# A transformer layer on eight cores: the first modulation split by channel tile, with the first projection interleaved

## The chip, the cores and the metric

The kernel runs on the 8 cores of one Trainium2 chip. Each core works on two of the sixteen batch elements and reads all weights; the cores exchange nothing. The metric is the device time of the slowest core, in microseconds (us), lower is better.

## The reference

One layer of a transformer with modulation by a condition `c` (adaptive layer norm), an attention and a feed-forward network with routed low-rank experts. What matters here is the beginning:

```python
# x: (16, 256, 256) batch, tokens, channels; c: (16, 256); wmod: (256, 6*256)
mod = (_silu(L0_c) @ L0_wmod).reshape(L0_c.shape[0], 6, 1, -1)
sa, ca, ga, sb, cb, gb = (mod[:, 0], mod[:, 1], mod[:, 2], mod[:, 3], mod[:, 4], mod[:, 5])
...
h = _layernorm(x, axis=-1) * (1 + ca) + sa
x = x + ga * _L0_attn_ref(h, L0_attn_w_qkv, L0_attn_w_o)   # 16 heads of 128
h = _layernorm(x, axis=-1) * (1 + cb) + sb
x = x + gb * _L0_ffn_ref(h, ...)
```

So `sa` and `ca`, the first two rows of the modulation, are needed before anything of the attention can be projected; the other four rows are needed much later.

## The kernel before

**Layout.** A core holds its 512 tokens (NB = 2 batch elements of 256) by channel: the 256 channels are KT = 2 tiles of 128 partitions, k=0 and k=1, and an operand such as `h_hi` is [128, 2, 512]. Matrix products are in three passes: each float32 operand is split into a rounded part (`_hi`) and the rest (`_lo`), and the product is hi x hi, hi x lo and lo x hi. ScalarE makes `_hi` of the weights by a cast, GpSimd `_lo` by a subtraction; of `h`, VectorE makes `_lo`. Plain float32 matmuls (warm-up and modulation, not the transposes) appear as two records each in the trace.

**Order.** There is no scheduler: each engine's program is written out by hand, runs in that order, and waits on semaphores. The program is a prologue, 24 steps of attention (eight for a head with both batch elements, sixteen for a head and one element), and a feed-forward part. In step i, TensorE computes the scores of head i and in between projects q and k of the next head (`project`).

**The prologue.** SyncE issues the loads on one queue: x in two transfers, `mod_first` (the weights of `sa` and `ca`), the q/k weights of head 0, then, after it has waited for the second x transfer, the v/o weights of head 0, head 1, `mod_rest`, and so on. VectorE takes the statistics of the tokens (four tiles of 128), GpSimd the power -1/2, VectorE normalises a tile at a time (line 1081). TensorE keeps itself busy with matmuls of ones (`warm_up`), transposes the normalised tiles into PSUM (`turn_tokens`, L484), computes the first modulation into `ps_v` (`first_modulation`, L475) and projects head 0 (`project_first`, L500 and L506). VectorE copies the modulation into `modT` (L1088, L1089). Then ScalarE modulates channel tile k=0 (`modulate`, L868) and VectorE k=1 (L1095): first into `h_hi`, rounded, then again into PSUM (`ps_s`) in float32, and VectorE subtracts the two for `h_lo` (L1102). The order of ScalarE is:

```python
split_hi(("qk", 0))                      # cast of head 0's q/k weights, L860
modulate(0, h_hi_by_k, h_hi_ready)       # k=0, two batch elements, L868
split_hi(("vo", 0))
modulate(0, xnT, h32_ready)
...
nc.scalar.activation(table_probe[:], minus_half[:, 0:QT], ACT.Exp)   # L970, loads the table of Exp
split_pair_hi(0, 0)                      # pair_hi<-ps_q, L889
split_pair_hi(0, 1)                      # pair_hi<-ps_k
split_hi(("qk", 1))                      # cast of head 1's q/k weights
```

`pair_hi` holds q and k of a head, rounded; `ps_q` takes q and k of batch element 0, `ps_k` those of element 1. `project(1)` waits until GpSimd has made `qk_lo` of head 1 (L1454), which comes behind that cast.

Of the kernel before, what the change touches and what calls it, by code (L numbers as in the profile page):

```python
# [9 lines left out]
ALU = mybir.AluOpType  # L10
# [132 lines left out]
class Memory:  # L143
# [11 lines left out]
    def sem(self, name):  # L155
        return self.ctx.enter_context(self.nc.semaphore(name))
# [21 lines left out]
def layer_kernel(nc, x_tok, x_chan, c_chan, mod_first, mod_rest, heads, ffn, router_w, out):  # L178
    with ExitStack() as ctx:
# [55 lines left out]
        h32_room = start.sb("h32_room", [P, KT, TOK])  # L235
        w_first = start.sb("mod_first_sb", [P, KT, 2 * D])
        w_rest = start.sb("mod_rest_sb", [P, KT, 4 * D])
# [67 lines left out]
        c_chan_loaded = sem("c_chan_loaded")  # L305
        mod_first_loaded, mod_rest_loaded = sem("mod_first_loaded"), sem("mod_rest_loaded")
        first_qk_loaded = sem("first_qk_loaded")
# [105 lines left out]
        def _(sp):  # L413
            def load_chunk(n):


                if BEFORE[n] is not None:
                    kind, c = CHUNKS[BEFORE[n]]
                    if kind == "ffn":
                        chunk_is_there(sp, c)  # L420
                    else:
                        sp.wait_ge(w_lo_ready, POOL_AT["vo", c] + 1)
                elif SLOT[n] >= RAW:
                    sp.wait_ge(*((xnT_ready, NB * QT), (h_lo_ready[0], NB), (mod_ready, 1))[SLOT[n] - RAW])
# [12 lines left out]
            load_chunk(0)  # L437
# [16 lines left out]
        def _(pe):  # L454
# [14 lines left out]

            def first_modulation():  # L470

                for n in range(2 * KT):
                    for k in range(KT):
                        moving = silu_c[:, k, :].unsqueeze(1).broadcast_to([P, P // NB, NB])
                        last = nc.tensor.matmul(ps_v[:, n * P:(n + 1) * P].rearrange("p (r b) -> p r b", b=NB), w_first[:, k, n * P:(n + 1) * P], moving,  # L475
                                                start=(k == 0), stop=(k == KT - 1))
                last.then_inc(mod_ready, 1)
# [9 lines left out]

            def project_first():

                w = [slice(n * DH, (n + 1) * DH) for n in range(2 * KT)]  # L490
                pe.wait_ge(w_hi_ready, AT["qk", 0] + 1)
                for part in (qk_hi, qk_lo):
                    if part is qk_lo:
                        pe.wait_ge(w_lo_ready, POOL_AT["qk", 0] + 1)
                    for k in (1, 0):
                        for b in range(NB):
                            if part is qk_hi:
                                pe.wait_ge(h_hi_ready[k], b + 1)
                            for t in range(2):
                                nc.tensor.matmul(pair_bank(0, b)[:, t], part[:, 0, w[t * KT + k]], h_hi[:, k, b * S:(b + 1) * S],  # L500
                                                 start=(k == 1 and t == 0 and part is qk_hi), stop=False, skip_group_check=True)
                for k in (1, 0):
                    for b in range(NB):
                        pe.wait_ge(h_lo_ready[k], b + 1)
                        for t in range(2):
                            last = nc.tensor.matmul(pair_bank(0, b)[:, t], qk_hi[:, 0, w[t * KT + k]], h_lo[:, k, b * S:(b + 1) * S],  # L506
                                                    start=False, stop=(k == 0), skip_group_check=True)
                        if k == 0:
                            last.then_inc(proj_ready, 1)

# [328 lines left out]
        def _(act):  # L839
# [231 lines left out]
        def _(dve):  # L1071
# [11 lines left out]

            def copy_first_modulation():

                dve.wait_ge(mod_ready, 1)
                rows = [ps_v[:, n * KT * P:(n + 1) * KT * P].rearrange("p (k c) -> p k c", k=KT)[:, :, 0:NB] for n in range(2)]
                nc.vector.tensor_copy(modT[:, SA], rows[SA]).then_inc(mod_copied, 1)  # L1088
                nc.vector.tensor_scalar(modT[:, CA], rows[CA], 1.0, None, ALU.add).then_inc(mod_copied, 1)  # L1089

# [14 lines left out]
            def copy_modulation():  # L1105
                dve.wait_ge(mod_ready, 4)
                rows = modT[:].rearrange("p r k b -> p (r k b)")[:, 2 * KT * NB:]
# [226 lines left out]
            for b in range(NB):  # L1334
                modulate(1, b, xnT, h32_ready)
                split_h_lo(1, b)
            for b in range(NB):
# [232 lines left out]
def build_program(nc):  # L1570
    shapes = dict(x_tok=[P, NB * QT, D], x_chan=[P, KT, TOK], c_chan=[P, KT, NB], mod_first=[P, KT, 2 * D],
                  mod_rest=[P, KT, 4 * D], heads=[HEADS, P, CHUNK], ffn=[FFN_CHUNKS, P, CHUNK], router_w=[P, KT, EXPERTS])
# [52 lines left out]
```

## Time and profile before

| | us |
|---|---|
| median of 3 runs | 252.43 (252.41 to 252.49) |
| the profiled execution | 250.88 |
| its span on the slowest core, core 0 | 249.1 |
| spans of the eight cores | 247.9 to 249.1 |

The time of a run is taken around the whole execution, the span from a core's first to its last instruction. In a timeline, a row gives the start and length in us, the engine, the line of the kernel, the operation, what it writes and reads, and a count where like instructions are merged; square brackets say how long the engine was idle ahead of it and what ended that. PE is TensorE, PEld its weight loads, DVE VectorE, ACT ScalarE, POOL GpSimd, and SPq the queue of SyncE.

### The profile page before, as it was taken

How to read it: one execution, taken by the hardware profiler on the slowest of the kernel's cores; microseconds unless marked ns; L12 is line 12 of the kernel's file. 1: busy time of each engine (PE TensorE's matmuls, PEld its weight loads, DVE VectorE, ACT ScalarE, POOL GpSimd, SP SyncE). 2: the span in 40 equal slices, each digit the busy share in tenths (PEclk: the TensorE clock that was granted, in tenths of full speed). 3: DMA queues.
4: the chain of work that ended last, by engine and by line, in shares of the span. 5: the costliest groups of instructions: out<-in, count | busy, mean ns of one | idle time of the engine just before them, and what ended most of it. 6: DMA issues, size and time to landing. Idle time of an engine off the chain costs nothing.

```text
span 249.1 us, 5352 instructions; the slowest of 8 cores (247.9 to 249.1 us)
## 1 busy us (share of the span) xinstructions
PE 241.1 (97%) x1934; PEld 234.1 (94%) x1934; DVE 174.9 (70%) x391; ACT 149.2 (60%) x396; POOL 140.5 (56%) x152
## 2 busy tenths in 40 slices
PE   7799999999999999999999999999999999999995
PEld 7689989999989998999999989999999999999994
DVE  1566787878777598888886985888756685333374
ACT  2186888888986756866677687745455333333331
POOL 2335598888894643643535428798957834333320
PEclk9999999999999999999999999999999999999999
DMA  6999434245271000220200000222200001000001
GB/s 130 281 282 316 174 107 147 89 166 173 42 247 55 0 1 3 84 84 4 84 3 0 1 3 3 85 85 87 84 3 0 0 3 43 3 0 5 0 0 42
DMA packets 5786, 18.17 MB, mean 73 GB/s; under 512 B 896, under 2 KB 1408, under 8 KB 5632
## 3 DMA queue, kind: packets, MB, share of 16 engines
q1 hardware_dynamic: 5616, 17.84, 22.8%
q8 instruction: 15, 0.25, 0.4%
q14 instruction: 11, 0.09, 0.2%
q10 hardware_dynamic: 144, 0.00, 0.0%
HBM read 17.31 MB, written 0.52 MB: 72 GB/s over the span
## 4 chain that ended last, share of the span: by engine, by line
PE 52%; issue 19%; POOL 16%; DVE 8%; DMA 2%; ACT 1%; POOLq 1%; SPq 0%; DVEq 0%
POOL late_lo L1454 4%; POOL second_weighted L1493 4%; PE ps_s L138 4%; POOL both_weighted L1498 3%; PE ps_s L140 3%; PE ps_o L138 3%; PE ps_s L139 3%; PE ps_v L138 3%; PE ps_k L138 3%; POOL first_weighted L1493 3%; PE ps_k L140 3%; PE ps_q L140 3%; PE ps_k L139 3%; PE ps_q L138 3%; PE ps_q L139 3%
## 5 line engine op out<-in xcount | busy, mean ns | idle before, releaser
L1463 POOL TENSOR_TENSOR wsum_lo<-wsum,wsum_hi 128x256 fp32r<-128x256 f32 (+1 forms) x24 | 22.2, 926 | 37.3 <-ACT wsum_hi L900 37.3
L1131 DVE TENSOR_REDUCE negmax<-ps_s 128x2 f32<-128x512 f32 x32 | 21.9, 686 | 13.3 <-PE ps_s L140 13.3
L1454 POOL TENSOR_TENSOR qk_lo<-raw_chunk,qk_hi 128x512 fp32r<-128x512 f32 x16 | 20.7, 1292 | 11.8 <-ACT qk_hi L860 11.8
L900 ACT CAST wsum_hi<-wsum 128x256 fp32r<-128x256 f32 (+1 forms) x24 | 11.5, 478 | 22.8 <-DVE wsum L1146 22.7
L1493 POOL TENSOR_TENSOR first_weighted<-glu,weightT 128x256 f32<-128x256 f32 x14 | 10.8, 770 | 25.4 <-DVE glu L1260 25.4
L883 ACT ACTIVATE probs<-ps_s,negmax 128x256 f32<-128x256 f32 x48 | 22.6, 474 | 2.8 <-DVE negmax L1131 2.8
L1454 POOL TENSOR_TENSOR vo_lo<-raw_chunk,vo_hi 128x512 fp32r<-128x512 f32 x16 | 20.7, 1294 | 2.9 <-ACT vo_hi L860 2.9
L1454 POOL TENSOR_TENSOR late_lo<-raw_chunk,late_hi 128x512 fp32r<-128x512 f32 x14 | 19.3, 1389 | 1.1 <-DVE chosen_by_rank L1225 1.1
L138 PE MATMUL ps_o<-values_hi,vo_hi 128*128 128x256 f32 x64 | 18.5, 289 | 0.7 <-DVE values_lo L1157 0.6
L138 PE MATMUL ps_s<-pair_hi 128*128 128x256 f32 x64 | 18.7, 292 | 0.2 <-ACT probs L883 0.2
L140 PE MATMUL ps_s<-pair_hi,pair_lo 128*128 128x256 f32 x64 | 18.1, 283 | 0.0
L139 PE MATMUL ps_s<-pair_lo,pair_hi 128*128 128x256 f32 x64 | 18.1, 282 | 0.0
L139 PE MATMUL ps_o<-values_lo,vo_hi 128*128 128x256 f32 x64 | 17.8, 279 | 0.0
L140 PE MATMUL ps_o<-values_hi,vo_lo 128*128 128x256 f32 x64 | 17.8, 278 | 0.0
L140 PE MATMUL ps_q<-h_hi,qk_lo 128*128 128x256 f32 x60 | 16.8, 280 | 0.0
L140 PE MATMUL ps_k<-h_hi,qk_lo 128*128 128x256 f32 x60 | 16.8, 280 | 0.0
L139 PE MATMUL ps_q<-h_lo,qk_hi 128*128 128x256 f32 x60 | 16.8, 280 | 0.0
L139 PE MATMUL ps_k<-h_lo,qk_hi 128*128 128x256 f32 x60 | 16.8, 280 | 0.0
L949 ACT CAST v_hi<-second_weighted 128x256 fp32r<-128x256 f32 x14 | 5.7, 407 | 18.5 <-POOL second_weighted L1493 18.3
L138 PE MATMUL ps_k<-h_hi,qk_hi 128*128 128x256 f32 x60 | 16.8, 279 | 0.0
L138 PE MATMUL ps_q<-h_hi,qk_hi 128*128 128x256 f32 x60 | 16.8, 279 | 0.0
L138 PE MATMUL ps_o<-v_hi,late_hi 128*128 128x256 f32 x56 | 16.3, 291 | 0.1
(306 smaller groups left out, 1012.2 us busy)
## 6 DMA issues: line engine op xcount, KB each, us to landing
raw_chunk<-heads SPq DMA_DIRECT2D x15, 512.0 KB, 4.9
raw_chunk<-ffn SPq DMA_DIRECT2D x12, 512.0 KB, 3.4
mod_rest_sb<-mod_rest SPq DMA_DIRECT2D x1, 1024.0 KB, 7.8
x_sb<-x_tok SPq DMA_DIRECT2D x2, 256.0 KB, 4.7
mod_first_sb<-mod_first SPq DMA_DIRECT2D x1, 512.0 KB, 6.9
raw_chunk<-heads SPq DMA_DIRECT2D x2, 256.0 KB, 6.0
x2T<-x_chan SPq DMA_DIRECT2D x1, 512.0 KB, 11.0
yT<-y_out SPq DMA_DIRECT2D x4, 128.0 KB, 1.9
```

What stands on the lines that cost most here:

```text
L138: nc.tensor.matmul(out, w_hi, x_hi, start=first, stop=False, **kw)
L139: nc.tensor.matmul(out, w_hi, x_lo, start=False, stop=False, **kw)
L140: return nc.tensor.matmul(out, w_lo, x_hi, start=False, stop=last, **kw)
L883: nc.scalar.activation(target, ps_s[j][:, t * S:(t + 1) * S], ACT.Exp, bias=negmax[:, n:n + 1], accum_out=rowsum[:, n:n + 1]).then_inc(pro ...
L900: nc.scalar.copy(wsum_hi[:, columns(i)], flat[:, columns(i)]).then_inc(wsum_hi_ready, 1)
L949: nc.scalar.copy(v_places_of(b, f, k)[0][:], src[:]).then_inc(v_hi_ready[k], 1)
L1131: nc.vector.tensor_reduce(negmax[:, j * QT:(j + 1) * QT], ps_s[j][:].rearrange("p (q s) -> p q s", q=QT), AX.X, ALU.max, negate=True).then ...
L1454: nc.gpsimd.tensor_tensor(lo, source, hi.bitcast(F32), ALU.subtract).then_inc(w_lo_ready, 1)
L1463: nc.gpsimd.tensor_tensor(wsum_lo[:, columns(i)], flat[:, columns(i)], wsum_hi[:, columns(i)].bitcast(F32), ALU.subtract).then_inc(wsum_lo ...
L1493: nc.gpsimd.tensor_tensor(target[:], glu[k][:], weightT[b][:, k, :], ALU.mult).then_inc(weighted[k], 1)
L1498: nc.gpsimd.tensor_tensor(both_w[:], first_w[(f + b) % 2][:], second_w[:], ALU.add).then_inc(weighted[2], 1)
```

## The change

The weights `mod_first` are laid out by channel tile, k=1 first, and loaded in two transfers of 256 KB, with the q/k weights of head 0 between them. `first_modulation(half)` computes `sa` and `ca` of one channel tile: half 0 is k=1, into `ps_v`, half 1 is k=0, into `ps_c`. Half 0 now stands after two of the four transposed tiles, half 1 after the first four matmuls of the projection (those of k=1 with `qk_hi` and `h_hi`). The projection then does all of k=1 and after that all of k=0. The three warm-up matmuls ahead of it go. VectorE copies the two halves apart; ScalarE, which modulates k=0, waits for both (`mod_copied` of 4).

```diff
-        w_first = start.sb("mod_first_sb", [P, KT, 2 * D])
+        w_first = start.sb("mod_first_sb", [P, KT, KT, 2 * P])
...
+        ps_first = ps_v, ps_c
...
                 if n == 0:
+                    sp.dma_start(w_first[:, 0], mod_first[:, 0]).then_inc(mod_first_loaded, 16)
                     sp.dma_start(raw[0][:, 0:QK], heads[0, :, 0:QK]).then_inc(first_qk_loaded, 16)
+                    sp.dma_start(w_first[:, 1], mod_first[:, 1]).then_inc(mod_second_half_loaded, 16)
                     sp.wait_ge(x_loaded[1], 16)
...
-            sp.dma_start(w_first[:], mod_first).then_inc(mod_first_loaded, 16)
             load_chunk(0)
...
-            def first_modulation():
-
-                for n in range(2 * KT):
+            def first_modulation(half):
+
+                for n in range(2):
                     for k in range(KT):
                         moving = silu_c[:, k, :].unsqueeze(1).broadcast_to([P, P // NB, NB])
...
+            def project_first(part):
+
+                def products(k, b, w, h, last=False):
+                    for t in range(2):
+                        done = nc.tensor.matmul(pair_bank(0, b)[:, t], w[:, 0, (t * KT + k) * DH:(t * KT + k + 1) * DH], h[:, k, b * S:(b + 1) * S],
+                                                start=(k == 1 and t == 0 and w is qk_hi and h is h_hi), stop=last, skip_group_check=True)
+                    return done
+
+                if part == 0:
+                    pe.wait_ge(w_hi_ready, AT["qk", 0] + 1)
                     for b in range(NB):
+                        pe.wait_ge(h_hi_ready[1], b + 1)
+                        products(1, b, qk_hi, h_hi)
+                    return
...
             warm_up(16)
-            turn_tokens(range(NB * QT - 1))
+            turn_tokens(range(QT))
             pe.wait_ge(silu_ready_c, 1)
             pe.wait_ge(mod_first_loaded, 16)
-            first_modulation()
-            turn_tokens(range(NB * QT - 1, NB * QT))
-            warm_up(3)
-            project_first()
+            first_modulation(0)
+            turn_tokens(range(QT, NB * QT))
+            project_first(0)
+            pe.wait_ge(mod_second_half_loaded, 16)
+            first_modulation(1)
+            project_first(1)
             project_values(0)
...
             def modulate(k, target, done):
 
-                act.wait_ge(mod_copied, 2)
+                act.wait_ge(mod_copied, 4)
...
-            copy_first_modulation()
+            copy_first_modulation(0)
             for b in range(NB):
                 modulate(1, b, h_hi_by_k, h_hi_ready)
-            for b in range(NB):
-                modulate(1, b, xnT, h32_ready)
-                split_h_lo(1, b)
+            modulate(1, 0, xnT, h32_ready)
+            split_h_lo(1, 0)
+            copy_first_modulation(1)
+            modulate(1, 1, xnT, h32_ready)
+            split_h_lo(1, 1)
             for b in range(NB):
                 split_h_lo(0, b)
```

TensorE's program from the warm-up to the first product with `qk_lo` stood like this before (`ps_s<-ident,x_sb` are the transposes, two to a token tile; `ps_v<-silu_c,mod_first_sb` is the modulation):

```order
L459 MATMUL ps_q<-ones 128x128 x16
L484 MATMUL ps_s<-ident,x_sb 128x128 x6
L475 MATMUL ps_v<-silu_c,mod_first_sb 128x128 x8
L484 MATMUL ps_s<-ident,x_sb 128x128 x2
L459 MATMUL ps_q<-ones 128x128 x3
L500 MATMUL ps_q<-h_hi,qk_hi 128x256 x2
L500 MATMUL ps_k<-h_hi,qk_hi 128x256 x2
L500 MATMUL ps_q<-h_hi,qk_hi 128x256 x2
L500 MATMUL ps_k<-h_hi,qk_hi 128x256 x2
L500 MATMUL ps_q<-h_hi,qk_lo 128x256 x2
```

And it stands like this now, in the same stretch:

```order
L461 MATMUL ps_q<-ones 128x128 x16
L486 MATMUL ps_s<-ident,x_sb 128x128 x4
L477 MATMUL ps_v<-silu_c,mod_first_sb 128x128 x4
L486 MATMUL ps_s<-ident,x_sb 128x128 x4
L494 MATMUL ps_q<-h_hi,qk_hi 128x256 x2
L494 MATMUL ps_k<-h_hi,qk_hi 128x256 x2
L477 MATMUL ps_c<-silu_c,mod_first_sb 128x128 x4
L494 MATMUL ps_q<-h_hi,qk_lo 128x256 x2
```

One modulation of eight matmuls became two of four. The first moved ahead of the third tile's transposes; the second stands behind four matmuls of the projection that wait for VectorE.

VectorE's program from the casts of the constants to the last `h_lo` stood like this before:

```order
L1330 CAST ident_bf<-ident 128x128
L1088 COPY modT<-ps_v 128x4
L1089 TENSOR_SCALAR modT<-ps_v 128x4
L1095 TENSOR_SCALAR h_hi<-ps_s,modT 128x256 x2
L1095 TENSOR_SCALAR ps_s<-ps_s,modT 128x256
L1102 TENSOR_TENSOR h_lo<-ps_s,h_hi 128x256
L1095 TENSOR_SCALAR ps_s<-ps_s,modT 128x256
L1102 TENSOR_TENSOR h_lo<-ps_s,h_hi 128x256 x3
```

And like this now:

```order
L1340 CAST ident_bf<-ident 128x128
L1098 COPY modT<-ps_v 128x2
L1099 TENSOR_SCALAR modT<-ps_v 128x2
L1105 TENSOR_SCALAR h_hi<-ps_s,modT 128x256 x2
L1105 TENSOR_SCALAR ps_s<-ps_s,modT 128x256
L1112 TENSOR_TENSOR h_lo<-ps_s,h_hi 128x256
L1098 COPY modT<-ps_c 128x2
L1099 TENSOR_SCALAR modT<-ps_c 128x2
L1105 TENSOR_SCALAR ps_s<-ps_s,modT 128x256
L1112 TENSOR_TENSOR h_lo<-ps_s,h_hi 128x256 x3
```

The copy of the second half, which ScalarE waits for, stands behind three instructions for k=1 and the first `h_lo`.

## Rows read from the trace of the kernel before

**Rows 1.** The page, part 1: busy time, share of the span, instructions

```profile
PE 241.1 (97%) x1934; PEld 234.1 (94%) x1934; DVE 174.9 (70%) x391; ACT 149.2 (60%) x396; POOL 140.5 (56%) x152
```

**Rows 2.** Waits of TensorE, 16 to 250 us: total, times, longest

```profile
PE ps_o L138 <- DVE values_lo L1157: 0.6, 2, 0.3
...
PE ps_s L138 <- ACT probs L883: 0.2, 1, 0.2
```

**Rows 3.** Spans and granted clock of the cores

```profile
core 0: 249.1 us, clock 1.000
...
core 4: 248.2 us, clock 1.000
```

**Rows 4.** Timeline of core 4, TensorE and then ScalarE

```profile
8.17 0.82 PE L484 MATMUL ps_s<-ident,x_sb 128*128 128x128 f32 x6
...
15.01 0.60 ACT L889 ACTIVATE pair_hi<-ps_q 128x512 fp32r<-128x512 f32 x1
```

**Rows 5.** Timeline of core 0, TensorE, 8 to 16 us

```profile
8.52 0.67 PE L484 MATMUL ps_s<-ident,x_sb 128*128 128x128 f32 x4 [1.37 <-DVE x_sb L1081]
9.43 0.44 PE L484 MATMUL ps_s<-ident,x_sb 128*128 128x128 f32 x2 [0.24 <-DVE x_sb L1081]
9.70 1.95 PE L475 MATMUL ps_v<-silu_c,mod_first_sb 128*128 128x128 f32 x16
...
12.67 0.47 PE L500 MATMUL ps_q<-h_hi,qk_hi 128*128 128x256 f32 x2
13.04 0.50 PE L500 MATMUL ps_k<-h_hi,qk_hi 128*128 128x256 f32 x2
...
15.68 0.49 PE L506 MATMUL ps_k<-h_lo,qk_hi 128*128 128x256 f32 x2
```

**Rows 6.** Timeline of core 0, VectorE, 8 to 16 us

```profile
8.96 0.73 DVE L1081 TENSOR_SCALAR x_sb<-x_sb,ln_meanvar,ln_rstd 128x256 f32<-128x256 f32 x2 [0.27 <-POOL ln_rstd L1513]
...
11.69 0.16 DVE L1088 COPY modT<-ps_v 128x4 f32<-128x4 f32 x1 [1.72 <-PE ps_v L475]
...
11.99 0.99 DVE L1095 TENSOR_SCALAR h_hi<-ps_s,modT 128x256 fp32r<-128x256 f32 x2
...
13.54 0.42 DVE L1102 TENSOR_TENSOR h_lo<-ps_s,h_hi 128x256 fp32r<-128x256 f32 x1
...
14.53 1.09 DVE L1102 TENSOR_TENSOR h_lo<-ps_s,h_hi 128x256 fp32r<-128x256 f32 x3
```

**Rows 7.** Timeline of core 0, ScalarE, 11 to 17 us

```profile
11.97 1.02 ACT L868 ACTIVATE h_hi<-ps_s,modT 128x256 fp32r<-128x256 f32 x2 [1.31 <-DVE modT L1089]
...
13.39 1.00 ACT L868 ACTIVATE ps_s<-ps_s,modT 128x256 f32<-128x256 f32 x2
...
15.88 0.60 ACT L889 ACTIVATE pair_hi<-ps_q 128x512 fp32r<-128x512 f32 x1
...
16.85 0.62 ACT L860 CAST qk_hi<-raw_chunk 128x512 fp32r<-128x512 f32 x1
```

**Rows 8.** Issues on SyncE's queue, time to landing, and ScalarE's first cast

```profile
1.65 0.42 SPq L436 DMA_DIRECT2D mod_first_sb<-mod_first  x1
6.88 0.33 SPq L429 DMA_DIRECT2D raw_chunk<-heads  x1
...
mod_first_sb<-mod_first SPq DMA_DIRECT2D x1, 512.0 KB, 6.9
...
10.04 0.62 ACT L860 CAST qk_hi<-raw_chunk 128x512 fp32r<-128x512 f32 x1 [5.10 <-DMA raw_chunk<-heads]
```

**Rows 9.** Timeline of core 0, GpSimd and TensorE's weight loads, 17 to 19 us

```profile
17.55 1.27 POOL L1454 TENSOR_TENSOR qk_lo<-raw_chunk,qk_hi 128x512 fp32r<-128x512 f32 x1 [2.68 <-ACT qk_hi L860]
...
18.90 0.19 PEld L138 LDWEIGHTS ps_q<-h_hi,qk_hi 128*128 128x128 f32 x1
```

**Rows 10.** Warm-up of core 0; busy time, granted clock, DMA of a stretch

```profile
1.71 3.14 PE L459 MATMUL ps_q<-ones 128*128 128x128 f32 x13 [1.71 <-POOL ones L1506]
...
6.00:16.00 10.00, 8.26 (x65) 7.43 (x64) 6.43 (x21) 4.62 (x9) 3.95 (x4) 1.00 0.96 285
```

More of the change, by code:

```diff
@@ L305, in layer_kernel @@
         c_chan_loaded = sem("c_chan_loaded")
-        mod_first_loaded, mod_rest_loaded = sem("mod_first_loaded"), sem("mod_rest_loaded")
+        mod_first_loaded, mod_second_half_loaded, mod_rest_loaded = sem("mod_first_loaded"), sem("mod_second_half_loaded"), sem("mod_rest_loaded")
         first_qk_loaded = sem("first_qk_loaded")
@@ L468, in modulation @@
                 last.then_inc(mod_ready, 1)
-            def first_modulation():
-                for n in range(2 * KT):
+            def first_modulation(half):
+                for n in range(2):
                     for k in range(KT):
                         moving = silu_c[:, k, :].unsqueeze(1).broadcast_to([P, P // NB, NB])
-                        last = nc.tensor.matmul(ps_v[:, n * P:(n + 1) * P].rearrange("p (r b) -> p r b", b=NB), w_first[:, k, n * P:(n + 1) * P], moving,
+                        last = nc.tensor.matmul(ps_first[half][:, n * P:(n + 1) * P].rearrange("p (r b) -> p r b", b=NB), w_first[:, half, k, n * P:(n + 1) * P], moving,
                                                 start=(k == 0), stop=(k == KT - 1))
@@ L485, in turn_tokens @@
                     last.then_inc(xnT_ready, 1)
[L488 to L495, printed above, removed]
-                        for b in range(NB):
[L497 to L502, printed above, removed]
-                    for b in range(NB):
[L504 to L509, printed above, removed]
@@ new lines, in project_first @@
+            def project_first(part):
[6 more added lines that the diff above has]
+                    pe.wait_ge(w_hi_ready, AT["qk", 0] + 1)
+                    for b in range(NB):
+                        pe.wait_ge(h_hi_ready[1], b + 1)
+                        products(1, b, qk_hi, h_hi)
+                    return
+                pe.wait_ge(w_lo_ready, POOL_AT["qk", 0] + 1)
+                for b in range(NB):
+                    products(1, b, qk_lo, h_hi)
+                for b in range(NB):
+                    pe.wait_ge(h_lo_ready[1], b + 1)
+                    products(1, b, qk_hi, h_lo)
+                for b in range(NB):
+                    pe.wait_ge(h_hi_ready[0], b + 1)
+                    products(0, b, qk_hi, h_hi)
+                for b in range(NB):
+                    products(0, b, qk_lo, h_hi)
+                for b in range(NB):
+                    pe.wait_ge(h_lo_ready[0], b + 1)
+                    products(0, b, qk_hi, h_lo, last=True).then_inc(proj_ready, 1)
@@ L1082, in normalise, with copy_first_modulation @@
                                         ALU.subtract, ALU.mult).then_inc(xn_ready, 1)
[L1084 to L1089, printed above, removed]
+            def copy_first_modulation(half):
+                dve.wait_ge(mod_ready, half + 1)
+                k = KT - 1 - half
+                nc.vector.tensor_copy(modT[:, SA, k], ps_first[half][:, 0:NB]).then_inc(mod_copied, 1)
+                nc.vector.tensor_scalar(modT[:, CA, k], ps_first[half][:, P:P + NB], 1.0, None, ALU.add).then_inc(mod_copied, 1)
             def modulate(k, b, target, done):
@@ L1105, in copy_modulation @@
             def copy_modulation():
-                dve.wait_ge(mod_ready, 4)
+                dve.wait_ge(mod_ready, KT + 3)
                 rows = modT[:].rearrange("p r k b -> p (r k b)")[:, 2 * KT * NB:]
@@ L1330, in _ @@
             nc.vector.tensor_copy(ident_bf16[:], ident[:]).then_inc(ones_r_ready, 1)
-            copy_first_modulation()
+            copy_first_modulation(0)
             for b in range(NB):
                 modulate(1, b, h_hi_by_k, h_hi_ready)
-            for b in range(NB):
-                modulate(1, b, xnT, h32_ready)
-                split_h_lo(1, b)
+            modulate(1, 0, xnT, h32_ready)
[3 more added lines that the diff above has]
+            split_h_lo(1, 1)
             for b in range(NB):
@@ L1570, in build_program @@
 def build_program(nc):
-    shapes = dict(x_tok=[P, NB * QT, D], x_chan=[P, KT, TOK], c_chan=[P, KT, NB], mod_first=[P, KT, 2 * D],
+    shapes = dict(x_tok=[P, NB * QT, D], x_chan=[P, KT, TOK], c_chan=[P, KT, NB], mod_first=[P, KT, KT, 2 * P],
                   mod_rest=[P, KT, 4 * D], heads=[HEADS, P, CHUNK], ffn=[FFN_CHUNKS, P, CHUNK], router_w=[P, KT, EXPERTS])
@@ L1605 @@
         heads=heads, ffn=ffn, router_w=tiles(np.asarray(L0_ffn_Wg).T),
-        mod_first=tiles(wmod[:, 0:2 * D]),
+        mod_first=tiles(wmod[:, 0:2 * D]).reshape(P, KT, 2, KT, P)[:, :, :, ::-1].transpose(0, 3, 1, 2, 4).reshape(P, KT, KT, 2 * P),
         mod_rest=tiles(wmod[:, 2 * D:]),
```

2 lines of the change are left out of this document (1 added, 1 removed).

## The prediction

> **What bounds the kernel now.** Read the page's line of busy times first: TensorE is busy 97% of the span [rows 1]. The waits of TensorE after 16 us are next: what stands there is five waits, 1.2 us together, the largest group 0.6 in two [rows 2]. So the long middle is one stream of matmuls, and what a change at the start is worth depends on when that stream gets going. The spans of the cores say the same: core 0 ends 0.9 us after core 4 (249.1 against 248.2) [rows 3], and its first cast of a q/k pair, `pair_hi<-ps_q`, starts 0.87 us later (15.88 against 15.01) [rows 4, 7]. From that cast to the end it is 233.2 us on both. A delay of that instruction is a delay of the end, one to one.
>
> So the question is when `pair_hi<-ps_q` starts, and when TensorE gets to `project(1)` behind it. Read the three timelines of core 0 side by side [rows 5 to 7]. The first modulation (16 records on TensorE) begins at 9.70 and ends at 11.65; VectorE copies its result at 11.69. At 11.97 ScalarE begins to modulate channel tile k=0, at 11.99 VectorE tile k=1. From 11.97 on ScalarE has no gap: two `h_hi`, the cast of the first v/o weights, two `ps_s`, a table load, a probe, and at 15.88 `pair_hi`, 3.91 in all. The last matmuls of the first projection end at 15.68 + 0.49 = 16.17, and those into `ps_q`, which the cast needs, some 0.33 earlier. So at 15.88 ScalarE's own chain and TensorE arrive together, and whatever starts ScalarE's work on k=0 later moves `pair_hi` by as much.
>
> **The change, part by part, on core 0.** Durations are those of the profiled execution, 250.88 us around a span of 249.1. The median of the runs is 252.43, and the same microseconds are added to it.
>
> *Transfers.* Before, mod_first (512 KB) is issued at 1.65 and lands 6.9 later, at 8.55; the first q/k weights land behind it at about 10.0, when ScalarE's wait for them ends [rows 8]. In the same queue, by bytes, the first half now lands before 8.55, the q/k weights at about 8.55, and the second half where the q/k weights landed, about 10.0. The issue that is added costs SyncE about 0.42 and stands ahead of its wait for x, which ends at 6.88 whatever was issued before: nothing. The first half is needed at 9.0 and the second at 11.95 (both below), so neither transfer is waited for.
>
> *First half of the modulation.* Four transposes (8.52, 0.67 long, the last starting at 8.92), and no longer six, stand ahead of it, so it begins at 9.03, without the third token tile. Records follow each other by (1.95 - 0.27)/15 = 0.112 [rows 5], so its eighth starts at 9.81. The four transposes that are left start at 9.92 and every 0.11, and end at 10.52; their tokens are ready by 8.96 + 0.73 = 9.69 [rows 6].
>
> *k=1 comes earlier.* From TensorE's end to VectorE's start it was 11.65 to 11.69, so VectorE starts `h_hi` for k=1 at 10.56, no longer 11.99: 1.43 earlier. The first four matmuls of the projection move with it, from 12.67 to 11.24; the second two wait for the second batch (13.04 before, 11.61 now), and the last starts at 13.04 + 0.50 - 0.28 - 1.43 = 11.83.
>
> *k=0 comes later.* The second half of the modulation stands behind these four. It starts at 11.95, its eighth record at 12.73, and it ends at 13.00. VectorE is free for the copy (its `ps_s` and `h_lo` of batch 0 end at 13.54 + 0.42 - 1.43 = 12.53) and copies at 13.04, 1.35 later than 11.69. ScalarE waits for all four copies before it touches k=0, and behind that wait stand, in order, the v/o cast, two `ps_s`, the table load, the probe and `pair_hi`. So ScalarE starts at 13.32, and `pair_hi` at 13.32 + 3.91 = 17.23.
>
> *Is TensorE later still?* The last two `h_lo` need ScalarE's second `ps_s`, which ends at 13.39 + 1.00 + 1.35 = 15.74. VectorE's two (three took 1.09) then end at about 16.2 and 16.6, and TensorE's last two pairs of matmuls, 0.06 + 0.49 behind each, at 16.8 (`ps_q`) and 17.1, which is 0.94 after 16.17. ScalarE's 17.23 is the later of the two for `pair_hi`, so the 1.35 stands. The three warm-up matmuls that go lay in a wait for VectorE; they give nothing back.
>
> *What is late next.* Behind `pair_hi` come ScalarE's cast of head 1's q/k weights (16.85, now 18.20) and GpSimd's `qk_lo` (17.55 to 18.82, now 18.90 to 20.17). TensorE needs that for `project(1)`, whose first weight load stood at 18.90, 0.08 behind it [rows 9]. TensorE would come there at 19.84, so it now waits, until about 20.25: 1.35 later. From there the stream is as before.
>
> *The sum*, as the path to the end of the modulation: start 0.67 earlier; then eight records 0.78, on to the transposes 0.11, four of these 0.60, to VectorE 0.04, VectorE's first `h_hi` to TensorE 0.68, the four matmuls 0.59, 0.12 on, and the second half 1.05, together 3.97, where 1.95 stood. -0.67 + 3.97 - 1.95 = **+1.35**. That is 252.23 for the profiled execution and **252.43 + 1.35 = 253.8** for the median, 0.5% slower.
>
> **Bounds of this sum.** The 0.67 is there because core 0 waited for x. If x lands later still, the first half hides in that wait wholly: the third tile's transposes start at 9.43 plus the delay, the fourth's at most 0.37 behind (two normalisations in 0.73), and end 0.38 after that, at 10.18 and not 10.52, so the loss is +1.0. On core 4 the transposes ran back to back, six in 0.82, behind a longer warm-up [rows 4]; there only two of them go, 0.22 and not 0.67, and the loss is +1.8, which brings it to 250.0, still under core 0's 250.45. Between +1.0 and +1.8 I take core 0's own +1.35, as the slowest core is the one that is timed.
>
> **Rules that speak against the change.** The second half of the weights comes as a transfer of its own. The 256 KB of q/k weights, a transfer of its own too, landed 1.46 behind the one ahead of it [rows 8], and the sum goes by that. The Trainium skill, "DMA: Bandwidth & Descriptors", Anatomy of one DMA, gives a transfer a fixed part of about 2.0 us besides its bytes; by that, an estimate, the second half would land at 12.0, just after it is needed, and the sum would be 1.4. TensorE also gets a wait it had not, 10.52 to 11.24, and two for `h_lo`. Its granted clock is 1.00, the 2.4 GHz level, from 6 to 16 us, through an idle stretch ahead of 8.52 as well [rows 5, 10]. The Trainium skill, "TensorE: Matmul & The Clock Gate", What's actually happening, says that the clock is gated down unless the array has been active; by that rule rival (c) has a chance.
>
> **Rivals.** (a) *Faster: the earlier k=1 decides.* The k=1 part of the projection comes 1.43 earlier; if the rest followed, the end would be at 251.0. For it: k=1 stood first in the projection. Against: `pair_hi` needs k=0, and the chain to it on ScalarE has no gap. It decides only if the second half ends before 11.65, that is, if TensorE ran it before the four matmuls, in its idle time up to 11.24; the written order has it behind them. 5%. (b) *No change: later waits swallow the loss.* Only 1.2 us of waits stand after 16 us, and cores 0 and 4 show that 0.87 at the start was not swallowed. 252.4. 7%. (c) *Slower than forecast: the clock falls to its half.* The early warm-up shows the price, 13 records in 3.14, over 0.2 each against 0.112 [rows 10]. That is 0.9 on the eight records of the second half, and as much again on the matmuls behind: 254.7 to 255.6. 6%. (d) *The second half lands late.* Each microsecond past 11.95 is one more at the end, and 10.0 is 1.95 away; with one more, 254.8. 3%. The forecast, with its bounds +1.0 to +1.8, has 79%.
>
> **Range and chances.** A measurement of this kernel can tell 0.2%, 0.5 us, from no change. The forecast alone spans 253.4 to 254.2; 253.2 to 254.5 leaves out (a), (b) and most of (c) and (d). Faster 5%, same 7%, slower 88%.
>
> **What would show it.** On a core whose transposes waited for x: the first modulation record near 9.0, VectorE's `h_hi` near 10.6, ScalarE's near 13.3, `pair_hi<-ps_q` near 17.2, still 3.9 behind; no wait of TensorE on the second transfer; 233.2 from `pair_hi` to the end. The forecast is wrong if ScalarE begins k=0 before 12, if `pair_hi` comes much less than 3.9 behind it, or if the rest of the span shrinks.

## The result, and the profile after

The changed kernel takes 253.55 us as the median of nine runs, against 252.41 for nine of the kernel before beside it. The ratio, which is of the means and leaves out a run of 273.6 us in which the cores of one die were granted a clock of 0.84, is 1.0062, with a 95% interval from 1.0041 to 1.0083: slower by 1.0 to 2.1 us. The forecast was +1.35, 253.8. Its size came out about right, but two of its steps did not, and they partly cancel. The start lost what was worked out, on some cores more; and 0.6 us came back later, where "one to one" was forecast.

The profiled execution took 253.02 us. The page's part 1, for its slowest core, answers to [rows 1]:

```profile
PE 242.7 (97%) x1928; PEld 236.3 (94%) x1928; DVE 174.4 (69%) x393; ACT 149.3 (59%) x396; POOL 140.3 (56%) x152
```

The spans and clocks of its cores answer to [rows 3]:

```profile
core 0: 249.7 us, clock 1.000
...
core 3: 249.2 us, clock 1.000
...
core 7: 251.2 us, clock 0.984
```

Cores 4 to 7 were granted less clock in this profile (below, on hardware), so cores 0 to 3 are read. Core 3 is the plain case. TensorE's timeline there, as in [rows 5]:

```profile
8.05 0.60 PE L486 MATMUL ps_s<-ident,x_sb 128*128 128x128 f32 x4
8.49 1.06 PE L477 MATMUL ps_v<-silu_c,mod_first_sb 128*128 128x128 f32 x8
...
10.79 0.47 PE L494 MATMUL ps_q<-h_hi,qk_hi 128*128 128x256 f32 x2 [0.81 <-DVE h_hi L1105]
...
11.50 1.05 PE L477 MATMUL ps_c<-silu_c,mod_first_sb 128*128 128x128 f32 x8
...
15.85 0.50 PE L494 MATMUL ps_q<-h_lo,qk_hi 128*128 128x256 f32 x2 [0.55 <-DVE h_lo L1112]
16.19 0.49 PE L494 MATMUL ps_k<-h_lo,qk_hi 128*128 128x256 f32 x2
```

VectorE there, as in [rows 6]:

```profile
10.10 0.99 DVE L1105 TENSOR_SCALAR h_hi<-ps_s,modT 128x256 fp32r<-128x256 f32 x2 [0.29 <-PE ps_s L486]
...
12.59 0.16 DVE L1098 COPY modT<-ps_c 128x2 f32<-128x2 f32 x1 [0.51 <-PE ps_c L477]
```

ScalarE there, as in [rows 7]:

```profile
12.85 1.02 ACT L878 ACTIVATE h_hi<-ps_s,modT 128x256 fp32r<-128x256 f32 x2 [2.82 <-DVE modT L1099]
...
16.69 0.58 ACT L899 ACTIVATE pair_hi<-ps_q 128x512 fp32r<-128x512 f32 x1
```

Read these three side by side. The second half of the modulation runs from 11.50, behind the four matmuls, and VectorE's copy of it is at 12.59. That copy is what ScalarE's `h_hi` waits for: idle 2.82 us, against 1.31 before [rows 7]. From the first modulation record to `pair_hi` it is 16.69 - 8.49 = 8.20; before it was 15.88 - 9.70 = 6.18 on core 0 [rows 5, 7]. TensorE's last matmuls into `ps_q`, which `pair_hi` needs, end at 15.85 + 0.50 = 16.35, 0.34 ahead of it, so ScalarE's chain is the later of the two; before, they ended at 15.84, 0.04 ahead.

Behind it, GpSimd's `qk_lo` of head 1, as in [rows 9]:

```profile
18.34 1.28 POOL L1466 TENSOR_TENSOR qk_lo<-raw_chunk,qk_hi 128x512 fp32r<-128x512 f32 x1 [2.61 <-ACT qk_hi L870]
```

and the first weight load of `project(1)`:

```profile
19.67 0.19 PEld L138 LDWEIGHTS ps_q<-h_hi,qk_hi 128*128 128x128 f32 x1 [0.21 <-POOL qk_lo L1466]
```

TensorE waits 0.21 for GpSimd, where it stood 0.08 behind it and did not wait before. But from `pair_hi` to the end it is 249.2 - 16.69 = 232.5, not 233.2.

**Where the start went otherwise.** On core 0 of the changed kernel TensorE's two rows are these:

```profile
11.32 0.51 PE L494 MATMUL ps_q<-h_hi,qk_hi 128*128 128x256 f32 x2 [1.32 <-ACT qk_hi L870]
...
11.90 1.05 PE L477 MATMUL ps_c<-silu_c,mod_first_sb 128*128 128x128 f32 x8
```

and ScalarE's first cast is this:

```profile
10.65 0.62 ACT L870 CAST qk_hi<-raw_chunk 128x512 fp32r<-128x512 f32 x1 [6.48 <-DMA raw_chunk<-heads]
```

The q/k weights land at 10.6 here, not 8.55. The cast ends behind VectorE's `h_hi`, the four matmuls wait for it, and the second half, which now stands behind them, waits with them: 8.66 from the first modulation record to `pair_hi`. On core 7 it is 8.67 for the same reason. On core 1 (8.77) the weights land early, at 8.05, and that costs as well. VectorE on core 1:

```profile
8.95 1.29 DVE L1338 CAST ones_r<-ones 128x128 fp32r<-128x128 f32 x1
```

and GpSimd on core 1:

```profile
8.76 1.40 POOL L1466 TENSOR_TENSOR qk_lo<-raw_chunk,qk_hi 128x512 fp32r<-128x512 f32 x1 [0.49 <-ACT qk_hi L870]
```

This small cast takes 0.22 on core 3, where GpSimd's `qk_lo` begins at 10.11. On core 1 it ends with `qk_lo`, and VectorE's copy of the first half stands behind it.

### The profile page after: what moved, and what is told of

Read it like the earlier page. It is cut to its first block, busy times and chain, and to the rows that moved or that the text cites. A ratio compares the mean times of both kernels' runs of the same rounds, so it can differ in the third digit from the quotient of the medians.

```text
span 251.2 us, 5343 instructions; the slowest of 8 cores (248.9 to 251.2 us)
## 1 busy us (share of the span) xinstructions
PE 242.7 (97%) x1928; PEld 236.3 (94%) x1928; DVE 174.4 (69%) x393; ACT 149.3 (59%) x396; POOL 140.3 (56%) x152
## 4 chain that ended last, share of the span: by engine, by line
PE 52%; issue 19%; POOL 16%; DVE 7%; DMA 3%; ACT 2%; POOLq 1%; SPq 0%; DVEq 0%
POOL late_lo L1466 4%; POOL second_weighted L1505 4%; PE ps_s L138 4%; POOL both_weighted L1510 3%; PE ps_s L140 3%; PE ps_s L139 3%; PE ps_o L138 3%; DMA raw_chunk<-heads 3%; PE ps_k L138 3%; PE ps_v L138 3%; PE ps_q L138 3%; PE ps_k L140 3%; PE ps_k L139 3%; PE ps_q L140 3%; PE ps_q L139 3%
```

## The experiments

Two theories of the loss stood first. *Theory one*: the place of the second half, behind four matmuls, holds up ScalarE. *Theory two*: the two transfers with the q/k weights between them cost the time. A third question came from the trace: what gives 0.6 us back. The starts are read from the profile's timelines of all eight cores. "Start" is from the first modulation record to `pair_hi<-ps_q`, "rest" from there to the end of the span, on cores at a granted clock that rounds to 1.00. "Core span" is the median span over all runs of the cores at a clock of 0.998 or more, less that of the kernel before beside it.

| kernel | start, us | rest, us | ratio to before (95%) | core span, us |
|---|---|---|---|---|
| before | 6.18 to 6.26 | 233.1 to 233.3 | | |
| changed | 8.20 to 8.77 | 232.5 to 232.7 | 1.0062 (1.0041 to 1.0083) | |
| e1 half early | 7.61 to 7.68 | | | |
| e2 half and copy early | 6.62 to 7.82 | | | |
| e3 probe early | 7.89 to 8.74 | | | |
| e4 transfers only | 6.18 to 9.34 | | | |
| e5 place alone | 8.21 to 8.55 | 232.5 to 232.7, two 233.2 | 1.0042 (1.0026 to 1.0058) | +1.1 |
| e6 one transfer, half and copy early | 6.62 to 7.09 | 232.4 to 233.3 | 1.0001 (0.9986 to 1.0017) | -0.2 |
| e7 the same, probe early | 6.48 to 6.57 | 232.5 to 233.2 | 0.9989 (0.9980 to 0.9998) | -0.2 |
| e8 before, add from PSUM | 6.18 to 6.38 | 232.9 to 233.3 | 0.9988 (0.9979 to 0.9998) | -0.3 |
| e9 before, four copies | 6.22 to 6.30 | 232.5 to 232.7, one 233.0 | 0.9981 (0.9957 to 1.0006) | -0.4 |
| e10 halves ahead | 8.21 to 8.70 | 232.5 to 232.7, two 233.0 and 233.1 | 1.0062 (1.0031 to 1.0094) | +1.2 |
| e11 changed again | 8.20 to 9.57 | 232.4 to 232.7, one 233.0 | 1.0044 (1.0021 to 1.0067) | +1.1 |
| e12 as e7, v/o cast late | 6.48 to 6.78 | 232.6 to 233.0 | 0.9994 (0.9960 to 1.0027) | -0.2 |

The first four ran on a chip where half of the cores were granted a clock of 0.96 to 0.98 in the kernel before as well; its median there was 255.21. So these four are judged by their starts.

**e1: the second half in front of the four matmuls.** The changed kernel with one line moved:

```diff
             first_modulation(0)
             turn_tokens(range(QT, NB * QT))
-            project_first(0)
             pe.wait_ge(mod_second_half_loaded, 16)
             first_modulation(1)
+            project_first(0)
             project_first(1)
```

> The changed kernel with one move taken back: the second half of the modulation (k=0) stands right behind the transposes on TensorE, ahead of the first four matmuls of the projection; VectorE's order stays. Measured from the first modulation record, the changed kernel has pair_hi 8.2 us behind it (cores 2, 3, 5, 6 of its trace), the kernel before 6.2. Theory one (the place of the second half holds up ScalarE): VectorE can copy it as soon as its first h_lo is done, 0.5 earlier, so pair_hi stands 7.7 behind and the time is about 0.2% under the changed kernel, +0.3% against before. On cores where the q/k weights land late, the second half no longer waits for them. Theory two (the split transfers cost the time): 8.2 stays, +0.5%.

Measured: 7.61 to 7.68 on all eight cores, a median of 254.84 (four runs) against 255.21. Of the 2.0 us that the start loses, the four matmuls ahead of the second half account for 0.6; VectorE's order still has its copy behind a `ps_s` and an `h_lo` of k=1. On five cores TensorE now waits 0.17 to 0.75 for the second half's weights, which the place of the copy hides.

**e2: the copy early too.** VectorE's `copy_first_modulation(1)` right behind its two `h_hi` of k=1, beside e1's edit.

> As the run before, and VectorE copies the second half right behind its two h_hi of k=1 instead of behind the first h_lo. Theory one: ScalarE begins 2.9 behind the first modulation record and not 4.4, pair_hi 6.7 and not 8.2; against before (6.2, but the first record 0.2 to 0.7 later) that is even, -0.1% to +0.1%. Theory two (transfers): still 8.2 and +0.5%.

Measured: 6.62 on one core, as expected, but 7.3 to 7.8 on the seven others, and a median of 254.91. TensorE on core 1 shows why:

```profile
11.83 1.16 PE L477 MATMUL ps_c<-silu_c,mod_first_sb 128*128 128x128 f32 x8 [1.02 <-DMA mod_first_sb<-mod_first]
```

The second half's weights are waited for on seven cores. Over the cores it starts between 10.3 and 11.8. In the changed kernel it starts at 10.7 to 11.9, so there the landing is only just hidden, by the very place that costs the time.

**e3: the table load and probe of Exp ahead of ScalarE's first cast**, in the changed kernel.

> The changed kernel with the table load and the probe, 1.45 us of ScalarE's chain ahead of pair_hi, moved in front of its first cast, where it idles. Theory one (ScalarE's chain decides, TensorE is 0.3 behind it): pair_hi moves up to TensorE's end into ps_q and no further, from 8.2 to 7.9 behind the first modulation record, -0.1% against the changed kernel. If ScalarE alone decided, it would be 6.75; if TensorE alone, 8.2.

Measured: 7.89 to 8.03 on seven cores, and 8.74 on one, where TensorE waited 0.57 for the second half's weights; a median of 255.36. `pair_hi` comes 3.54 behind `h_hi` and not 3.85, and ScalarE then waits for TensorE's `ps_q`. So ScalarE's chain without a gap was only 0.3 longer than TensorE's; the time shows nothing of it.

**e4: the transfers of the change, in the kernel before.** The modulation by halves stands in the old place, one copy for both:

```diff
-            sp.dma_start(w_first[:], mod_first).then_inc(mod_first_loaded, 16)
...
+                    sp.dma_start(w_first[:, 0], mod_first[:, 0]).then_inc(mod_first_loaded, 16)
                     sp.dma_start(raw[0][:, 0:QK], heads[0, :, 0:QK]).then_inc(first_qk_loaded, 16)
+                    sp.dma_start(w_first[:, 1], mod_first[:, 1]).then_inc(mod_second_half_loaded, 16)
```

> The kernel before with only the transfers changed: two of 256 KB with the q/k weights between them, the second half's matmuls waiting for theirs, all eight in their old place and one copy for both. Theory one: no difference that can be measured, pair_hi 6.2 behind the first modulation record as before, TensorE waiting for the second transfer on no more than one core in four. Theory two (the split transfers cost the time): +0.5%.

Measured: the expectation of no difference fell. The median is 256.93 against 255.21, and the start 6.4 to 9.3 on seven cores, 6.18 on one alone. (On core 0, with 9.34, TensorE waited 2.03 for the second half, and its granted clock was 0.51 from 12 to 15 us behind that.) Core 1, TensorE:

```profile
8.45 1.06 PE L480 MATMUL ps_v<-silu_c,mod_first_sb 128*128 128x128 f32 x8
10.61 1.16 PE L480 MATMUL ps_v<-silu_c,mod_first_sb 128*128 128x128 f32 x8 [1.09 <-DMA mod_first_sb<-mod_first]
```

Where both halves are needed at once, the second transfer is waited for. It does not follow that the changed kernel, which needs it later, pays for it; e5 and e11 settle that for most cores.

**e5: the place alone.** The changed kernel with the one transfer of before; there is no second semaphore to wait for.

> The changed kernel with its first modulation weights in one transfer ahead of the q/k weights, as in the kernel before; the place of the two halves on TensorE is that of the changed kernel. Theory one (the place costs): the second half still stands behind the four projection matmuls, so from the first modulation record to pair_hi it is 8.2 us on every core (6.2 before) with no wait for the second half's weights, and the kernel stays slower than before by 0.5 to 1.2 us. Theory two (the second transfer costs, the place is covered): without it the time is within 0.2% of the kernel before.

Measured: 1.0042, and 8.21 to 8.28 on seven cores. Core 4, ScalarE:

```profile
12.67 1.02 ACT L876 ACTIVATE h_hi<-ps_s,modT 128x256 fp32r<-128x256 f32 x2 [2.25 <-DVE modT L1097]
...
16.52 0.58 ACT L897 ACTIVATE pair_hi<-ps_q 128x512 fp32r<-128x512 f32 x1
```

The same chain as in the changed kernel, 3.85 long, and with the transfers of before the same loss on the median core as the changed kernel has in e11, 1.1. Theory two falls for this loss; what the transfers add stands on single cores.

The two cores with a rest of 233.2, and those of e6, e7 and e10 with 233.0 and over, lose it behind the last matmul, which starts 229.3 to 229.6 behind `pair_hi` on them as on the others (229.9 to 230.2 in the kernel before). SyncE's wait for the last piece of the output to land is 2.2 us on core 6 of e5 and core 0 of e6, and 1.7 on core 4 of e5.

**e6: one transfer, the half and its copy early.** e5 with the edits of e2.

> As the run before it, with the second half on TensorE right behind the last transposes and VectorE's copy of it behind the two h_hi of k=1. Theory one, with the transfer out of the way: 6.6 to 6.7 us from the first modulation record to pair_hi on all eight cores, which begins up to 0.67 earlier than in the kernel before, so the time is that of the kernel before within 0.2%, faster rather than slower. Rival: the interleaving itself costs TensorE more than its waits did (the four matmuls and the second half in each other's way), and it stays over 0.2% slower.

Measured: 6.62 to 6.70 on seven cores, 7.09 on one whose q/k weights landed late; 1.0001. Core 4, TensorE:

```profile
8.97 1.13 PE L476 MATMUL ps_v<-silu_c,mod_first_sb 128*128 128x128 f32 x8
...
10.37 1.06 PE L476 MATMUL ps_c<-silu_c,mod_first_sb 128*128 128x128 f32 x8
11.34 0.48 PE L493 MATMUL ps_q<-h_hi,qk_hi 128*128 128x256 f32 x2
```

The second half runs in the time in which TensorE would wait for `h_hi`, as rival (a) wanted, and the loss is gone: e5 and e6 differ in nothing but the places of the second half and of its copy, and the core span goes from +1.1 to -0.2. No gain beyond the interval takes its place. Against the kernel before, e6 also has the 0.6 that comes back later; e9 (below), which has that alone, shows -0.4. So the interleaving with both halves early is not shown to gain anything by itself.

**e7: the probe early as well.**

> As the run before it, with ScalarE's table load and probe of Exp ahead of its first cast, where it is idle. If ScalarE's chain from h_hi of k=0 to pair_hi is what bounds the start, pair_hi comes 3.5 us behind that h_hi, no longer 3.85, with TensorE's last matmuls as the next bound, so 6.3 from the first modulation record; that is 0.3 to 0.5 us earlier than in the kernel before. The end follows by as much if later work follows one to one, and by none of it if VectorE's and GpSimd's waits at 30 to 35 us take it back.

Measured: 0.9989, the interval just under 1: 0.3 us faster than before. Core 4, ScalarE:

```profile
12.13 1.02 ACT L876 ACTIVATE h_hi<-ps_s,modT 128x256 fp32r<-128x256 f32 x2 [0.94 <-DVE modT L1097]
...
15.84 0.60 ACT L897 ACTIVATE pair_hi<-ps_q 128x512 fp32r<-128x512 f32 x1 [1.28 <-PE ps_q L493]
```

3.71 and not the 3.5 expected. Core 4, TensorE:

```profile
14.13 0.50 PE L493 MATMUL ps_k<-h_lo,qk_hi 128*128 128x256 f32 x2 [0.48 <-DVE h_lo L1110]
```

It waits last for VectorE's `h_lo` of k=1, and from there to the last matmuls into `ps_q`, which end at 15.80, it has no gap. In e3 its last wait, 0.55 on core 2, was for an `h_lo` of k=0, which VectorE makes behind ScalarE.

**e8: the add from PSUM.** On core 0 of the kernel before, VectorE at 31 us, which no row ahead of the prediction showed:

```profile
30.68 0.49 DVE L1142 TENSOR_SCALAR ps_s<-ps_s,rinv 128x256 f32<-128x256 f32 x1
31.68 0.48 DVE L1146 SCALAR_TENSOR_TENSOR wsum<-probs,rinv,ps_s 128x256 f32<-128x256 f32 x1 [0.51 <-DVE ps_s L1142]
32.08 0.17 DVE L1108 COPY modT<-ps_o 128x16 f32<-128x16 f32 x1
32.28 0.97 DVE L1110 TENSOR_SCALAR modT<-modT 128x4 f32<-128x4 f32 x1
```

and GpSimd beside it:

```profile
30.67 1.30 POOL L1454 TENSOR_TENSOR qk_lo<-raw_chunk,qk_hi 128x512 fp32r<-128x512 f32 x1 [1.94 <-ACT qk_hi L860]
31.93 1.30 POOL L1454 TENSOR_TENSOR vo_lo<-raw_chunk,vo_hi 128x512 fp32r<-128x512 f32 x1
```

The same place on core 0 of the changed kernel:

```profile
31.85 0.49 DVE L1152 TENSOR_SCALAR ps_s<-ps_s,rinv 128x256 f32<-128x256 f32 x1
32.46 0.48 DVE L1156 SCALAR_TENSOR_TENSOR wsum<-probs,rinv,ps_s 128x256 f32<-128x256 f32 x1
...
33.06 0.17 DVE L1120 TENSOR_SCALAR modT<-modT 128x4 f32<-128x4 f32 x1
```

Two things differ, on all eight cores alike: `wsum` starts 1.00 behind the scaling and not 0.61, and the add of 1 takes 0.95 to 0.98 and not 0.17. In the kernel before, the add starts 0.35 after GpSimd's `vo_lo` and ends with it; 0.4 us earlier it would have come before. Edit:

```diff
-                nc.vector.tensor_scalar(modT[:, CB], modT[:, CB], 1.0, None, ALU.add)...
+                nc.vector.tensor_scalar(modT[:, CB].rearrange(...), ps_mod[1][:, plus_one:plus_one + KT * NB], 1.0, None, ALU.add)...
```

> The kernel before with one instruction changed: VectorE's +1 on the second choice of modulation rows reads PSUM and no longer SBUF. In the kernel before that instruction took 0.95 to 0.98 us at 31 to 32 us on all eight cores and ended with GpSimd's vo_lo; in the changed kernel it took 0.17 on all eight. Theory (it waits for GpSimd over SBUF, and this is where part of the start's loss is given back): 0.17 here too, and pair_hi to the end 232.6 and not 233.2 on cores at a granted clock of 1.00, some 0.3 to 0.6 us off the time. Rival (the wait is hidden, or only moves): pair_hi to the end stays at 233.2.

Measured: the add takes 0.16 on all cores, so it had waited for GpSimd over its operand in SBUF. But `wsum` still starts 1.00 behind the scaling, and the rest is 232.9 to 233.3: a gain of 0.1 to 0.2 of the 0.6. The ratio is 0.9988. Theory and rival each have a part; the delay ahead of `wsum` was still open.

**e9: VectorE two instructions longer.** The kernel before, with one part of the change that seemed to cost next to nothing:

```diff
-                nc.vector.tensor_copy(modT[:, SA], rows[SA]).then_inc(mod_copied, 1)
-                nc.vector.tensor_scalar(modT[:, CA], rows[CA], 1.0, None, ALU.add).then_inc(mod_copied, 1)
+                for k in (1, 0):
+                    nc.vector.tensor_copy(modT[:, SA, k], rows[SA][:, k]).then_inc(mod_copied, 1)
+                    nc.vector.tensor_scalar(modT[:, CA, k], rows[CA][:, k], 1.0, None, ALU.add).then_inc(mod_copied, 1)
```

> The kernel before with one part of the change alone: VectorE copies the first modulation rows in four instructions and no longer two, in the old place, so that its stream is two instructions longer from there on, as in the changed kernel. In the kernel before, one wsum instruction of VectorE at 31 us starts 1.00 us after the scaling ahead of it on all eight cores, with nothing in the profile that it waits for, and 0.61 in the changed kernel; the +1 behind it then falls into GpSimd's vo_lo and takes 0.97. Theory (the 0.40 hangs on the place in VectorE's instruction stream): 0.61 here, the +1 0.17, pair_hi to the end 232.6 and not 233.2; pair_hi itself 0.15 later; so 0.3 to 0.6 us faster than before. Rival (the wait belongs to when things happen at the start): 1.00, 0.97 and 233.2 as in the kernel before, and 0.15 us slower.

Measured: VectorE on core 0:

```profile
30.15 0.49 DVE L1143 TENSOR_SCALAR ps_s<-ps_s,rinv 128x256 f32<-128x256 f32 x1
30.76 0.48 DVE L1147 SCALAR_TENSOR_TENSOR wsum<-probs,rinv,ps_s 128x256 f32<-128x256 f32 x1
...
31.36 0.17 DVE L1111 TENSOR_SCALAR modT<-modT 128x4 f32<-128x4 f32 x1
```

0.61 and 0.17 on all eight cores, and 247.9 - 15.40 = 232.5 for the rest, as in the changed kernel, without anything of the interleaving. The median is 250.88 against 251.4; 0.9981, with 1 still inside the interval. Every other kernel agrees on all of its cores: those with the two more instructions show 0.60 to 0.61 and 0.17, and e4 and e8, which lack them, 1.00 and over ahead of `wsum`. So the 0.6 that came back hangs on two more instructions in VectorE's program.

How it reaches TensorE, its weight loads on core 0 of the kernel before show:

```profile
35.26 0.19 PEld L138 LDWEIGHTS ps_v<-h_hi,vo_hi 128*128 128x128 f32 x1 [0.41 <-DVE values_lo L1157]
...
71.54 0.19 PEld L546 LDWEIGHTS ps_c<-wsum_hi,ones_r 128*128 128x128 f32 x1 [0.39 <-issue]
```

The first waits for VectorE's late `values_lo`; what ends the second wait the profile does not name. On all eight cores of the kernel before these two loads wait 0.40 to 0.42 and 0.38 to 0.39; in e9 it is 0.04 to 0.05 and 0.15 to 0.22, and on cores 0 to 3 of the changed kernel 0.05 and 0.18 to 0.22. About half of the 0.6 comes back at each.

Of all versions e7 and e8 alone have their intervals under 1, and barely, each with 0.3 us; e7 has the early order and the shifted program both, and its core span is no lower than e9's.

**e10: the halves ahead, and e11: the changed kernel again.** e10 swaps two lines, so that both halves are issued ahead of the q/k weights.

> The changed kernel with its two transfers of modulation weights one behind the other and the q/k weights behind both; the place on TensorE as in the changed kernel. If the order of the transfers costs nothing beside the place, 8.2 to 8.3 us from the first modulation record to pair_hi on all eight cores and the same time as the changed kernel within 0.1%; if it has a share, this kernel is 0.2 to 0.7 us faster than the changed one, and still over 0.2% slower than before.

> The changed kernel itself, beside the others of this call on one chip. If the transfers have a share in its loss, some of its cores show over 8.5 us from the first modulation record to pair_hi, behind q/k weights or a second half that land late, and it is 0.2 to 0.7 us slower than with the halves ahead of the q/k weights; if only the place counts, 8.2 on all cores and the same time.

Measured: 1.0062 and 1.0044, with intervals that overlap, and core spans +1.2 and +1.1; e5 had +1.1. By the starts, 8.2 to 8.3 on all cores fell for e10: four are at 8.44 to 8.70, where the q/k weights, now last, hold up the four matmuls. In e11 two are over 8.5: 8.84, where the weights landed early (8.74) and VectorE's last two normalisations took 1.69, not 0.73, beside GpSimd's `qk_lo`; and 9.57, where they landed late. None of the orders is better by more than can be told. The worst of them, core 3 of e11, ScalarE:

```profile
12.08 0.62 ACT L870 CAST qk_hi<-raw_chunk 128x512 fp32r<-128x512 f32 x1 [6.96 <-DMA raw_chunk<-heads]
```

and two stretches of that core (busy time of PE, PEld, DVE, ACT and POOL, granted clock, DMA share, GB/s):

```profile
12.00:13.80 1.80, 1.05 (x9) 1.05 (x10) 0.85 (x2) 0.62 (x1) 1.03 (x1) 1.00 0.95 307
13.80:17.20 3.40, 3.37 (x17) 3.08 (x16) 1.11 (x4) 2.11 (x5) 0.75 (x2) 0.50 0.99 293
```

Behind a wait of 1.89 us for these weights, the clock of TensorE is granted at half, its 1.2 GHz level, for 3.4 us. That is rival (c), on one core of one run.

**e12: the v/o cast behind both modulations of k=0**, beside e7.

> One transfer, second half and its copy early, probe early, and ScalarE's cast of the v/o weights moved from between the two modulations of k=0 to behind both. If the last h_lo on VectorE, and with them TensorE's last matmuls, wait for ScalarE's second modulation, that comes 0.5 us earlier and pair_hi comes 3.2 to 3.4 us behind h_hi of k=0, no longer 3.71; the end then follows by 0.3 to 0.4, which makes it 0.2 to 0.35% faster than the kernel before. Rival: VectorE's own instructions set the last h_lo, 3.7 stays, and it is 0.1% faster at most.

Measured: the rival held. `pair_hi` comes 3.71 behind `h_hi`, as in e7 (3.90 on one core), and the ratio is 0.9994. Core 4, TensorE:

```profile
13.88 0.50 PE L493 MATMUL ps_k<-h_lo,qk_hi 128*128 128x256 f32 x2 [0.25 <-DVE h_lo L1110]
...
15.39 0.39 PE L493 MATMUL ps_k<-h_lo,qk_hi 128*128 128x256 f32 x2
```

From 13.88 on its matmuls follow each other without a wait; the last wait is for VectorE's `h_lo` of k=1, which does not depend on ScalarE.

## Why the prediction was right, and where not

*The place of the second half: right.* From the first modulation record the prediction gave 1.53 to VectorE's `h_hi`, 4.29 to ScalarE's, and 17.23 - 9.03 = 8.20 to `pair_hi`. Core 3 shows 1.61, 4.36 and 8.20, and `pair_hi` 3.84 behind ScalarE's `h_hi`. e5 has the loss with the transfers of before, and e6, which differs from it by the place of the second half and of its copy alone, has none, so it is shown.

*The first half begins earlier: right, between its bounds.* From the first transpose to `pair_hi` it is 8.64 on core 3 of the changed kernel. Before it was 7.36 on core 0, whose transposes waited for x, and 6.84 on core 4, where they ran back to back [rows 4, 5, 7]: a loss of 1.28 and of 1.80, where 1.35 and 1.8 were forecast.

*"Neither transfer is waited for": wrong on some cores.* The first half was waited for 0.41 on core 0 of the profile (on three cores the kernel before waited for its one transfer too). The q/k weights were to land at 8.55. They came between 8.05 and 10.6, and the four matmuls waited for their cast on cores 0 and 7 of the profile and longer on core 3 of e11. The second half was given 1.95 in hand. e2 shows it landing at 10.3 to 11.8, against a start at 10.7 to 11.9 in the changed kernel; only the costly place hid that, and in e3, with the same transfers, not on one core. The section of the Trainium skill that the prediction weighed ("DMA: Bandwidth & Descriptors", Anatomy of one DMA) gives its fixed part for transfers that GpSimd issues, while SyncE issues these. By it the estimate was 12.0; no run shows that much, though e2's latest core, at 11.83, is nearer to it than to 10.0. That q/k weights which land early set GpSimd's `qk_lo` against VectorE's cast (core 1) was not thought of.

*`project(1)` follows GpSimd: right.* It came 19.67 - 16.69 = 2.98 behind `pair_hi`, where 3.02 was forecast.

*"From there the stream is as before": wrong.* `pair_hi` to the end was to stay at 233.2 and is 232.5, so one of the prediction's own signs of being wrong, that the rest of the span shrinks, came. No later wait of TensorE swallowed the loss, as rival (b) had it: e9 has the 0.6 without the loss. VectorE lost 0.4 and then 0.8 us at 31 us in the kernel before, and does not in the changed one; e9 gets this from two copies alone. With that, one wait of TensorE's weight loads of 0.4 goes and another is halved. The sum thus lacked a term of -0.6 that has nothing to do with the order of the start.

*The size.* 1.3 to 1.8 lost less 0.6 is 0.7 to 1.2, and the median core of e11 is 1.1 longer. The slowest core is often one whose weights landed late, or that was granted less clock, and so the first measurement gave 1.0 to 2.1. That the forecast of 1.35 is near is in part luck: these two errors have opposite signs.

What makes VectorE wait 0.4 us ahead of that one `wsum` is not settled. In the kernel before, one of the transfers of instructions (8 KB each, on a queue of their own) falls between 32.2 and 33 on core 0, behind `wsum`; in e9 it falls between 30.1 and 30.8, ahead of it. One of 16 KB on another queue starts at 31.64 in the kernel before, 0.04 ahead of `wsum`, and 0.49 behind `wsum` in e9. Which of them, if any, `wsum` has to do with is not shown. The Trainium skill, "Runtime: NRT & Kernel Launch", Instruction fetch mechanics, says that an engine's instructions are refilled block by block from memory, mostly hidden. A block's end would be a place fixed in the program that two instructions shift, which is what was seen; that it is this was not tested further.

## What to carry to other kernels

When a producer is split so that one consumer starts early, check what the other half is queued behind, and who waits for *both*: the loss here was the second half's place behind four matmuls, for an engine whose chain had no slack. Splitting a transfer moved each landing by a microsecond or two either way here; one that must not be late belongs in front, and one that comes early starts the next engine early too. When the rest of a kernel changes by some tenths that no listed wait of the bottleneck explains, look at its weight loads too, and compare, on the other engines, how far each instruction starts behind the one ahead of it, in both kernels: here a program two instructions longer ran the rest 0.6 us faster.

## What the runs showed of the hardware

VectorE can wait for GpSimd where its operand lies in SBUF. The add of 1 over four elements took 0.95 to 0.98 us on eight of eight cores when it met GpSimd's `vo_lo`, 0.17 when it came before it, and 0.16 when it read PSUM, and the cast of `ones` took 1.29 and not 0.22 beside `qk_lo`. `wsum`, with one tensor in SBUF and one in PSUM, ran its 0.48 beside GpSimd's `qk_lo`. The Trainium skill, "SBUF — State Buffer", SBUF: two separate sides, says that the two share a pair of ports under an exclusive lock, which the instruction that starts first holds for its whole length; the traces agree, as `vo_lo` starts 0.35 ahead of the add and the two end together.

Besides 1.00 and 0.50 the profiles show a granted clock of 0.81. On cores 4 to 7 of the changed kernel's profile it stands in stretches after 44 us; core 5, by windows with columns as above:

```profile
45.00:50.00 5.00, 5.00 (x40) 5.00 (x39) 3.48 (x8) 4.16 (x12) 4.88 (x4) 0.81 0.27 90
52.00:58.00 6.00, 6.00 (x51) 5.95 (x50) 4.33 (x10) 5.02 (x14) 5.59 (x5) 1.00 0.78 232
60.50:65.00 4.50, 4.50 (x36) 4.50 (x36) 2.53 (x5) 3.47 (x9) 4.50 (x5) 0.81 0.17 68
```

There the rest took 234.2 to 234.7 us, 1.6 to 2.1 more than on cores 0 to 3 of the same run. The kernel before had cores at a mean clock of 0.977 on the chip of the first four runs, and no core of e11's profile was under 0.99, so it does not belong to the change.
